# Attention with narrow score rows masked by TensorE, maxima copied out first, reciprocal and product in separate slots

**Trace summary.** How to read it: one execution, slowest core, us unless ns; L and a number is a source line. 1 busy time by engine, 2 the same in 40 slices (tenths; PEclk the granted TensorE clock), 3 DMA queues, 4 the chain that set the end, 5 groups by cost and what they waited for, 6 DMA issues and landing times. The chain is left out here.

```text
span 4205.4 us, 60689 instructions
## 1 busy us (share of the span) xinstructions
PE 3374.6 (80%) x21452; PEld 1522.8 (36%) x21452; DVE 3592.4 (85%) x6348; ACT 2249.4 (53%) x3974; POOL 2620.3 (62%) x2515
## 2 busy tenths in 40 slices
PE   5979999999994999999567777777777777777467
PEld 3623333333332555565222222222222222222166
DVE  5768888888855999999289999999999999999966
ACT  5626666666672333333265665666665565665422
POOL 1102322222222888887188888988889898988823
PEclk8969999999996999999778887888888888887689
DMA  4884565656513111110112222222222222212122
GB/s 146 279 175 67 75 88 67 88 75 82 77 32 87 35 44 47 47 43 26 47 48 52 69 59 62 67 58 50 54 69 60 66 65 56 67 51 52 40 93 83
DMA packets 273931, 299.55 MB, mean 71 GB/s; under 512 B 34559, under 2 KB 204662, under 8 KB 273622
## 3 DMA queue, kind: packets, MB, share of 16 engines
q1 hardware_dynamic: 273630, 295.68, 31.7%
HBM read 210.22 MB, written 84.51 MB: 70 GB/s over the span
## 5 line engine op out<-in xcount | busy, mean ns | idle before, releaser
L1679 POOL TENSOR_TENSOR d_dBu<-d_dtu,d_Bn 128x1024 f32<-128x1024 f32 x512 | 1202.7, 2377 | 157.7 <-DVE d_h L1746 157.5
L1525 ACT ACTIVATE d_dA<-d_dt,d_decay 128x512 f32<-128x512 f32 x1024 | 688.6, 687 | 414.2 <-DVE d_h L1746 412.5
L745 ACT ACTIVATE b_P<-b_pT 128x512 f32<-128x512 f32 (+1 forms) x1120 | 571.4, 576 | 328.8 <-PE b_pT L653 328.5
L1746 DVE TENSOR_TENSOR_SCAN d_h<-d_dA,d_last_h,d_dBu 128x512 f32<-128x512 f32 x512 | 616.9, 1265 | 21.2 <-ACT d_dA L1525 18.2
L1746 DVE TENSOR_TENSOR_SCAN d_h<-d_dA,d_dBu 128x512 f32<-128x512 f32 x512 | 587.1, 1205 | 50.3 <-ACT d_dA L1525 47.9
L775 DVE CUSTOM_DVE_ANT_0 b_pS<-b_pS,mask_qk 128x512 f32<-128x512 f32 (+3 forms) x1024 | 581.2, 618 | 50.1 <-PE b_pS L663 45.1
L663 PE MATMUL b_pS<-KS,QS 99*128 99x512 bf16 (+3 forms) x1536 | 471.4, 339 | 71.7 <-DVE b_Gc L775 47.3
L625 POOL TENSOR_SCALAR_AFFINE_SELECT b_P<-b_P 128x128 f32<-128x128 f32 (+2 forms) x608 | 191.4, 321 | 506.1 <-ACT b_P L745 493.3
L653 PE MATMUL b_pT<-QS,KS 118*128 118x512 bf16 (+3 forms) x1536 | 450.1, 330 | 19.5 <-ACT b_gT L729 16.3
L1753 DVE TENSOR_TENSOR d_h<-d_h,d_C 128x2048 f32<-128x2048 f32 x192 | 434.6, 2263 | 0.5 <-PE d_C L1408 0.5
L1408 PE MATMUL d_C<-d_bc,d_pick 96*128 96x512 bf16 x256 | 118.0, 461 | 359.5 <-DVE d_h L1753 359.2
(11 more groups left out here) (300 smaller groups left out, 5906.5 us busy)
## 6 DMA issues: line engine op xcount, KB each, us to landing
d_Bn<-scratch_bs SPq DMA_DIRECT2D x64, 1024.0 KB, 8.2
scratch_parts<-a_part SPq DMA_DIRECT2D x48, 512.0 KB, 4.1
QS<-scratch_parts SPq DMA_DIRECT2D x192, 128.0 KB, 7.3
KS<-scratch_parts SPq DMA_DIRECT2D x192, 128.0 KB, 7.8
scratch_v<-a_v SPq DMA_DIRECT2D x16, 1024.0 KB, 7.6
V<-scratch_v SPq DMA_DIRECT2D x32, 512.0 KB, 11.7
a_x<-in_L_attn_x_dram SPq DMA_DIRECT2D x16, 512.0 KB, 7.6
scratch_o<-b_O SPq DMA_DIRECT2D x16, 512.0 KB, 10.2
```

The lines of the kernel that those rows point to most:

```text
L745: act.activation(t[:, heads[0]:heads[-1] + 1, c * CH:c * CH + w], pT[:, place % RING, 0:len(heads) * w].rearrange("p (h w) -> p h w", w=w) ...
L1525: act.activation(dA[:, m % 2, :], dt[:, c.k % 2, m, :], ACT.Exp, scale=decay[:, m, n:n + 1]).then_inc(dA_d, 1)
L1679: pool.tensor_tensor(dBu[:, n % 2, 2 * j:2 * j + 2, :], dtu[:, c.k % 2, 2 * j:2 * j + 2, :], Bn[:, n // BG % 2, n % BG, :].unsqueeze(1).to ...
L1746: dve.tensor_tensor_scan(h[:, n % HS, m, :], dA[:, m % 2, :], dBu[:, n % 2, m, :], start, ALU.mult, ALU.add).then_inc(scanned, 1)
```

**Old kernel.**

| | us |
|---|---|
| median of 3 runs | 4213.02 (4206.23 to 4219.05) |
| profiled execution, its own time | 4207.32 |
| its span | 4205.4 |
| PE busy in the span | 3374.6 (80%) |
| DVE busy | 3592.4 (85%) |
| ACT busy | 2249.4 (53%) |
| POOL busy | 2620.3 (62%) |
| in 300 us of the attention (700 to 1000): PE, DVE, ACT, POOL busy | 278.94, 256.69, 200.20, 86.12 |

**Task.**

```python
H = 16; hd = 16
q, k, v = split(x @ W_qkv)                    # B, H, T, hd
attn = einsum('bhqd,bhkd->bhqk', q, k) / sqrt(hd)
attn = attn - slope[h] * |k_pos - q_pos|      # -inf where k_pos < q_pos
out = einsum('bhqk,bhkd->bhqd', softmax(attn), v)
out = out.transpose(0, 2, 1, 3).reshape(B, T, D) @ W_out
```

**Modification.**

- The maximum pass over the narrow diagonal pieces (256 and 128 wide, two heads each, four pieces a unit) is masked by a second matmul of the identity and a bf16 mask, accumulated in the bank, and then reduced in one plain reduction for both heads. The 24 diagonal pieces of one head (512 or 384 wide) keep VectorE's masked pass.
- ScalarE copies the turned maxima before the outputs.
- VectorE's reciprocal stays behind piece 8; the product moves behind piece 10.
- The constant in the block-mask rows of Q becomes -1024 instead of -1e30, and a second mask tile in bf16 is made once.

```diff
+BELOW = -1024.0
...
+            for t in ("mask_qk", "mask_bf"):
+                pool.affine_select(out=K[t][:, 0:P], in_=K[t][:, 0:P], compare_op=ALU.is_ge, fill=MASKED,
+                                   base=0, pattern=[[1, P]], channel_multiplier=-1).then_inc(id_done, 1)
...
-            dve.memset(edge[:, 0, :], MASKED).then_inc(edge_set, 1)
+            dve.memset(edge[:, 0, :], BELOW).then_inc(edge_set, 1)
...
-                    last = pe.matmul(p, QS[0:R0 + NPART, g, h, qt * P:(qt + 1) * P], KS[0:R0 + NPART, g, h, first:first + w], start=True, stop=True)
+                    last = pe.matmul(p, QS[0:R0 + NPART, g, h, qt * P:(qt + 1) * P], KS[0:R0 + NPART, g, h, first:first + w], start=True, stop=(c > 0 or len(heads) == 1))
+                    if c == 0 and len(heads) > 1:
+                        last = pe.matmul(p[:, 0:P], K["ident_bf"][:, :], K["mask_bf"][:, :], start=False, stop=True)
...
                     if j == G_AT:
+                        if joined is not None:
+                            lift_maxima(joined)
                         if turned is not None:
                             lift(turned)
-                        if joined is not None:
-                            lift_maxima(joined)
...
+            def invert(u):
+                wait(dve, o_tr, u.times(1, 1))
+                dve.reciprocal(rden[:, :, :], turned_rows()[:, :, :, HD]).then_inc(r_done, 1)
+
             def normalise(u):
 
-                g = u.k % NG
-                o = pO[:, :].rearrange("p (t h c) -> p t h c", h=HG, c=VW)
-                wait(dve, o_tr, u.times(1, 1))
-                dve.reciprocal(rden[:, :, :], o[:, :, :, HD]).then_inc(r_done, 1)
+                g, o = u.k % NG, turned_rows()
                 wait(dve, r_done, u.times(1, 1))
...
-                        if c == 0:
-                            for n, h in enumerate(heads):
-                                last = dve.tensor_tensor_reduce(out=pS[:, j % RING, n * w:(n + 1) * w], in0=pS[:, j % RING, n * w:(n + 1) * w], in1=K["mask_qk"][:, 0:w],
-                                                                scale=-1.0, scalar=-MASKED, op0=ALU.add, op1=ALU.min, accum_out=maxima[:, h, qt:qt + 1])
+                        if c == 0 and len(heads) == 1:
+                            last = dve.tensor_tensor_reduce(out=pS[:, j % RING, 0:w], in0=pS[:, j % RING, 0:w], in1=K["mask_qk"][:, 0:w],
+                                                            scale=-1.0, scalar=-MASKED, op0=ALU.add, op1=ALU.min, accum_out=maxima[:, heads[0], qt:qt + 1])
...
                     if j == 8 and turned is not None:
+                        invert(turned)
+                    if j == 10 and turned is not None:
                         normalise(turned)
```

More of the change, by code:

```diff
@@ L140, in _ @@
             pool.memset(K["mask_qk"][:, :], 0.0).then_inc(id_set, 1)
-            pool.wait_ge(id_set, 3)
+            pool.memset(K["mask_bf"][:, :], 0.0).then_inc(id_set, 1)
+            pool.wait_ge(id_set, 4)
             for t in ("ident", "ident_bf"):
@@ L144, in _ @@
                                    base=0, pattern=[[-1, P]], channel_multiplier=1).then_inc(id_done, 1)
-            pool.affine_select(out=K["mask_qk"][:, 0:P], in_=K["mask_qk"][:, 0:P], compare_op=ALU.is_ge, fill=MASKED,
-                               base=0, pattern=[[1, P]], channel_multiplier=-1).then_inc(id_done, 1)
+            for t in ("mask_qk", "mask_bf"):
+                pool.affine_select(out=K[t][:, 0:P], in_=K[t][:, 0:P], compare_op=ALU.is_ge, fill=MASKED,
+                                   base=0, pattern=[[1, P]], channel_multiplier=-1).then_inc(id_done, 1)
             q_edge, k_edge, own = edge[:, 0, :], edge[:, 1, :], (NROW + 2 * NPART) * EDGE
@@ L158, in _ @@
                                base=EDGE - 1 - own, pattern=[[-1, T]], channel_multiplier=EDGE).then_inc(edge_set, 1)
-            pool.wait_ge(id_done, 3)
+            pool.wait_ge(id_done, 4)
         @block.scalar
@@ L753, in _, with turned_rows @@
             dve.wait_ge(gc_set, 1)
+            def turned_rows():
+                return pO[:, :].rearrange("p (t h c) -> p t h c", h=HG, c=VW)
+            def invert(u):
+                wait(dve, o_tr, u.times(1, 1))
+                dve.reciprocal(rden[:, :, :], turned_rows()[:, :, :, HD]).then_inc(r_done, 1)
             def normalise(u):
-                g = u.k % NG
-                o = pO[:, :].rearrange("p (t h c) -> p t h c", h=HG, c=VW)
-                wait(dve, o_tr, u.times(1, 1))
-                dve.reciprocal(rden[:, :, :], o[:, :, :, HD]).then_inc(r_done, 1)
+                g, o = u.k % NG, turned_rows()
                 wait(dve, r_done, u.times(1, 1))
@@ L787, in _ @@
             units(dve, step)
+            invert(LAST)
             normalise(LAST)
@@ L2080, in kept @@
             return {n: stack.enter_context(nc.sbuf_tensor(n, shape, dt)) for n, (shape, dt) in shapes.items()}
-        K = kept(ctx, {"ident": ([P, P], F32), "ident_bf": ([P, P], BF16), "mask_qk": ([P, CH], F32),
+        K = kept(ctx, {"ident": ([P, P], F32), "ident_bf": ([P, P], BF16), "mask_qk": ([P, CH], F32), "mask_bf": ([P, P], BF16),
                        "sa0": ([P, KD, B], F32), "ca0": ([P, KD, B], F32), "sb1": ([P, KD, B], F32), "cb1": ([P, KD, B], F32)})
```

**Estimate beforehand.** Bound: an attention path handed between TensorE and VectorE, with ScalarE's copies at unit start. Terms 0.25 + 0.35 - 0.35 save 0.25 us a unit, 8 us over 32 units: 4205 us, range 4186 to 4219.

**After the run.** The kernel needs nearly the same time, 0.41% less.

The kernel takes 4195.26 us (median of 6 runs, 4189.13 to 4199.98) against 4210.58 us before (6 runs beside it): ratio 0.9959, 95% interval 0.9946 to 0.9972, so 15.3 us or 0.4% faster. The granted clock of TensorE in the 300 us of the attention is 1.00 in both traces.

What follows compares the result with a forecast made beforehand.

Steps and rivals of the forecast that it cites:

- all three signs: Per attention unit: narrow-row masks save 0.25 us, copying maxima first saves 0.35, separating reciprocal and product costs 0.35.
- the three places where the parts act: VectorE's narrow pieces at the unit's end, TensorE's wait for copied maxima, and its wait before the first output sum.
- Masks: Narrow rows at the unit's end: 0.25 us less, counting only VectorE's saving before the hand-over to TensorE.
- Maxima copied first: TensorE's 0.54 us wait for copied maxima: transposes gain about 0.35 us, as the outputs' copy ends 0.2 us later.
- Reciprocal and product apart: Before TensorE's first output sum: product about 0.6 us later, one 0.2 us product already behind it; 0.35 us more.
- The masking products on TensorE: Eight added products on the narrow pieces: under 0.1 us each, about half falling into TensorE's waits.
- The prediction's rival: Each mask product drains TensorE, 0.2 us or more: eight cost 1.6 us, kernel about 4235 us; slower had chance 0.11.
- VectorE's throughput: Rival theory of the experiments: VectorE's work paces attention; its saved time gives the whole 0.50 us; no chance stated.

**Why the prediction was right, and half as large as the gain.**

**The main cause.** The attention runs 32 units of work one after another, and the kernel is faster because each became 0.50 us shorter: 0.31 us by the masks, 0.48 us by the order of ScalarE's copies, less 0.28 us for the split of reciprocal and product. Each was measured in a kernel of its own: with the masks alone the unit takes 30.06 us, with the order alone 29.89 us, with both and without the split 29.59 us, before 30.37 us and with the whole change 29.87 us. The largest part is the one that removes no work: ScalarE copies the turned row maxima, which TensorE waits for, ahead of the outputs. The prediction had all three signs and the three places where the parts act (4205 us, range 4186 to 4219); the measured 4195.26 us lies inside, but the gain is 15.3 us where 8 us was forecast, and the outcome that it held likeliest, a time within 0.3% of before, did not come: it is 0.4%. What was off are the sizes of the terms: all three erred to the same side, by 0.06, 0.13 and 0.07 us a unit, so none made up for another.

**Masks: forecast -0.25 us a unit, measured -0.31.** The prediction said that only what VectorE saves ahead of the maximum that TensorE waits for counts. That holds: with TensorE's mask for the 128-wide pieces alone, which lie behind that maximum, the unit takes 30.36 us, as before. Ahead of it, four masked passes of VectorE over the 256-wide pieces (0.38 us each) become two plain reductions. The size was off because a reduction was priced at 0.64 us from a row that counts two of them with the end of the second; start to start it is 0.61 us (810.87, 811.48 and 812.08 us after the change), and 1.53 less 1.22 is 0.31 us.

**Maxima copied first: forecast -0.35, measured -0.48. This is the term that was sized worst.** TensorE's 0.54 us wait for the copied maxima was read rightly, and 0.2 us was charged against it because the copy of the outputs comes later. That took the gain of the transposes, which turn the copied outputs back, to be no more than the wait, and it is more. The two copies of ScalarE start only 0.16 us apart (816.25 and 816.41 us), since the second begins before the 0.25 us of the first are over. And before, the transposes started 0.71 us after the outputs had been copied (828.31 against 827.60 us), behind a score piece and a maximum piece that were held up by the very wait for the maxima; after, those pieces are issued while ScalarE copies, and the transposes start 0.05 us after it (817.46 against 817.41 us). 0.71 less 0.05 less 0.16 is 0.50 us, close to what was measured.

**Reciprocal and product apart: forecast +0.35, measured +0.28.** With the product of outputs and reciprocals moved behind two more maximum pieces, TensorE, which needs it before the next unit's first output sum, now waits 0.95 us for it. The prediction put this product 0.6 us later than the maximum that TensorE waited for before, less one product of TensorE's, 0.2 us, that hid a part. Counted from the start of VectorE's ninth maximum piece, TensorE went on after 2.41 us (832.84 less 830.43) and reached its output sum after 2.68 us (833.11); after the change the output sum starts after 2.94 us (822.58 less 819.64). So the product came 0.53 us later, 0.27 us of it was hidden, and 0.26 us is left, near the 0.28 us that the two kernels differ by. Left out was what the split does save: the reciprocal is followed by an independent piece after 0.26 us (820.25 and 820.51 us), where the product that depends on it started only after 0.39 us (831.04 and 831.43 us).

**The masking products on TensorE: forecast under 0.1 us each, about half of it in waits.** They start 0.06 us apart, as forecast. But the prediction's sum charges nothing for the half that it did not place in waits, and gives no reason; that this did no harm is luck. The unit lost the full 0.31 us that VectorE saved, so none of their time lengthened it: TensorE's step ahead of the next unit's first wide maximum piece shrank from 0.64 to 0.29 us, 0.07 us above a step without a wait. That the room is now nearly used up is shown by issuing them twice: 0.36 us a unit more. The prediction's rival, products that drain the array at 0.2 us each, would have made that 1.6 us. The Trainium skill, "TensorE: Matmul & The Clock Gate", section "Back-to-back issue gap", gives about 56 ns between single products of 128 columns at the full clock and about 81 ns in a stream of weight loads and products. The 128-column products of this kernel, each with a weight load and up to twelve in a row, start 0.055 to 0.06 us apart, so the measurement here bears out the first figure and not the second.

**Why not VectorE's throughput.** VectorE is the busiest engine of the whole span by the profile (85%), and was busy for 257 of 300 us in this stage before the change and 253 after. If the stage went as fast as VectorE's work allows, changing the order of ScalarE's two copies would be worth nothing; it alone took 0.48 us off the unit. The Trainium skill, "Perfetto Trace Analysis", section "Identifying the Most-Contended Engine", advises to optimise the engine with the highest occupancy first, and warns that matmul busy time is no good measure for TensorE. Of VectorE, ScalarE and GpSimd that points to VectorE here, and TensorE's busy time is higher still (279 of 300 us before). Neither share foretold the gain: ScalarE, 200 of 300 us busy, held the most valuable wait.

**What to carry to other kernels.**

In a pipeline where engines pass buffers (here banks of PSUM) back and forth, price a change at the hand-over, where one engine waits for the other's result: time saved ahead of the result that the other engine waits for counts, time saved behind it becomes a wait. When an engine has two results to deliver at one place, look at which one blocks more work, and deliver the short one that unblocks a queue first. Parts of a change with opposite signs hide in one total, so time them apart; here the kernel without the split is the best of those run (4190.50 us against 4214.42 before).

**What the runs showed that was not expected.**

- The steady part of the stage is periodic to about 0.01 us in every kernel, while whole executions scatter by about 10 us. One profile settles a tenth of a microsecond per unit, which the total times of single runs could not.
- The parts add up almost exactly: 0.31 and 0.48 us alone, 0.78 together. The prediction added its terms without asking whether they do. In the changed kernel, 0.30 us of the masks' saving is left at the next unit's second maximum piece, and the copies' 0.46 us comes on top of it by the eighth.
